# Head 7's output weights split one step sooner on GpSimd, its probability sums moved to GpSimd, low context part last

## The chip, the cores and the metric

The kernel runs on all 8 NeuronCores of one Trainium2 chip. Each core computes a share of the result of its own and exchanges nothing with the others; the time is that of the slowest core, in device microseconds, and the figure compared is the median of several executions. The engines of a core are TensorE (PE, matmuls), VectorE (DVE), ScalarE (ACT), GpSimd (POOL) and SyncE (SP, which issues the transfers here). They run their own instruction streams and meet only at semaphores.

## The reference

The result is the input plus two layers that both act on the layer-normalised input: an ordinary attention with 16 heads of 8, and a second layer with 8 heads of 128 whose value and output projections are mixtures of 8 experts. The change touches only the second layer:

```
gate_v, gate_o = top-2 of 8 sigmoid gates per token and head, normalised
q = einsum(x, q_w); k = einsum(x, k_w)
v = sum over experts e of (x @ v_w[h, e]) * gate_v[h, e]
att = softmax(q @ k.T / sqrt(128))
ctx = att @ v
out = sum over h, e of gate_o[h, e] * (ctx[h] @ o_w[h, e])
```

x is 2 x 1024 x 128 in float32. A core handles 256 queries against the 1024 keys of its batch.

## The kernel before

Matrices that need more precision than one pass gives are held as a high and a low part. A product of two such matrices is then three matmuls into one accumulation: high with high, low with high, high with low (`product`, lines 752 to 756). The high part is a rounding copy on ScalarE, the low part the difference, on GpSimd for weights and on VectorE for the context.

After the first layer comes a loop of eight steps, one for each head h = 0 to 7 (`H2` is 8), and a short last piece. In step s the engines compute scores, exponentials and context of head s, the values of head s + 1, and the outputs of head s - 1. The order of items within a step is written out in `step_order`; every engine walks through the same list and does its part of each item:

- ("S", s, k): scores, two token tiles at a time, on TensorE; ScalarE's exponentials go to `prob`.
- ("V", h, t, half): values for VectorE, four experts of two tiles; VectorE adds them up, weighted, in `v_f`.
- ("A", h, t): the other four experts of tile t, t from 0 to 5, weighted by ScalarE into `prod` (`weigh`, L576) and added by GpSimd (`add_parts`, L401, L404, L408), three tiles at a time.
- ("M", h, t) and ("T", h): score maxima and their transpose.
- ("R", s, k): context products (`context`, L857), then `move_context` on ScalarE (`ctx_hi`, L641) and `split_context` on VectorE (`ctx_lo`, L1187).
- ("N", h): transpose of the probability sums (`turn_sums`, L865), from which VectorE makes the gates `go` (L1166 to L1169).
- ("O", h, half): output products (`outputs`), accumulated by VectorE in `acc` (L1130), 8 instructions a half.

The last step (s = 7) has only

```
return [*scores, post[0], post[1], products[0], post[2], *products[1:]]
```

where post is N, O first half and O second half of head 6, and after it come N, O, O of head 7.

PSUM is handed out by number. Scores, A and T items take turns over three single banks: an item may be filled when the one three before it in that series is freed (`fill`). V, M, N and O items take turns over two double banks: an item waits for the one two before it (`room`).

The probability sums of head s (`p_sum`) add the two wide buffers of exponentials and then fold them twice, three instructions (1024, 512 and 256 columns). For heads 0 to 6 `sum_probs` does them on GpSimd (L418, L421, L422); for head 7 `sum_last` does them on VectorE (L1180 to L1182), queued behind the gates of head 6 and ahead of all output accumulations of head 6. The semaphore `den_ready` releases `turn_sums`.

Output weights of head h come from HBM into the single buffer `raw_o` (SyncE, L311, which waits until the low part of head h - 1 is made), are rounded by ScalarE (`round_o`, L556) and split by GpSimd (`split_o`, L375). In every step but the last `round_o` of head s stands after the fourth scores of step s; in step 7 it stands after the second. `split_o(s)` follows `sum_probs(s)` on GpSimd; for head 7 it is GpSimd's last instruction, after both `add_parts` of head 7.

## Time and profile before

| what | value |
|---|---|
| median of 3 runs | 290.97 us (290.75 to 292.12) |
| profiled execution | 290.81 us |
| its span, slowest core | 289.0 us (all cores 285.4 to 289.0) |
| TensorE busy | 269.4 us (93%) |
| VectorE busy | 218.4 us (76%) |
| ScalarE busy | 159.0 us (55%) |
| GpSimd busy | 156.2 us (54%) |

Busy time of TensorE counts pipelined matmuls and says little of how fast they run. The chain that ended last is 83% TensorE, 7% VectorE and 6% ScalarE. All rows below are of core 4, the slowest, with times from the start of its span.

### The profile page before, as it was taken

To read this page: it belongs to the slowest core of one execution; us is meant where nothing else is said; L and a number is where in the kernel's file an instruction comes from. 1 tells how busy PE (TensorE), PEld (TensorE's weight loads), DVE (VectorE), ACT (ScalarE), POOL (GpSimd) and SP (SyncE) were. 2 spreads that over 40 slices of the span, in tenths; PEclk is the share of its full clock that TensorE was granted. 3 is DMA by queue.
4 is the path that set the end of the run, shared out by engine and by line. 5 is a ranking of instruction groups with operands and counts; after the bars stand their busy time and mean duration, and the time that the engine had idled before them with its cause. 6 is when DMAs were issued, how large, how long until landed. Compare 5 with 4: busy or idle time off the path is not lost.

```text
span 289.0 us, 4571 instructions; the slowest of 8 cores (285.4 to 289.0 us)
## 1 busy us (share of the span) xinstructions
PE 269.4 (93%) x1540; PEld 210.4 (73%) x1540; DVE 218.4 (76%) x623; ACT 159.0 (55%) x386; POOL 156.2 (54%) x113
## 2 busy tenths in 40 slices
PE   7599697999999899999999999999999999999943
PEld 7488475555565556878888888888888888888832
DVE  0855776999867435576887887887887888888685
ACT  1127986887886874563653653653653653553400
POOL 5030437030530454378777778777778777478900
PEclk9799997999999999999999999999999999999987
DMA  7500000001000020211012012012012001002000
GB/s 169 186 3 0 0 0 2 1 2 73 2 0 0 2 74 2 74 73 73 19 57 73 19 58 73 11 63 73 12 63 73 0 3 73 1 2 73 0 0 18
DMA packets 3480, 10.84 MB, mean 37 GB/s; under 512 B 385, under 2 KB 898, under 8 KB 3330
## 3 DMA queue, kind: packets, MB, share of 16 engines
q1 hardware_dynamic: 3168, 10.23, 10.4%
q10 hardware_dynamic: 290, 0.33, 0.6%
q8 instruction: 12, 0.20, 0.3%
q14 instruction: 10, 0.08, 0.1%
HBM read 10.43 MB, written 0.13 MB: 37 GB/s over the span
## 4 chain that ended last, share of the span: by engine, by line
PE 83%; DVE 7%; ACT 6%; DMA 2%; issue 1%; DVEq 0%
PE psum L754 16%; PE psum L756 15%; PE psum L755 15%; PE psum L857 8%; PE psum L920 7%; PE psum L905 6%; PE psum L769 4%; DVE acc L1130 3%; PE psum L818 3%; DMA x_all<-in_x 2%; PE psum L695 2%; ACT q_t L562 2%; PE psum L697 1%; DVE max_pad L1105 1%; ACT q_t L451 1%
## 5 line engine op out<-in xcount | busy, mean ns | idle before, releaser
L576 ACT ACTIVATE prod<-psum,gates 128x128 f32<-128x128 f32 x192 | 54.7, 370 | 51.8 <-PE psum L756 51.8
L1130 DVE SCALAR_TENSOR_TENSOR v_f<-psum,gates,v_f 128x128 f32<-128x128 f32 x256 | 69.6, 342 | 6.5 <-PE psum L756 6.5
L754 PE MATMUL psum<-wv_hi,x_hi 128*128 128x512 f32 x128 | 57.0, 445 | 1.1 <-ACT q_t L562 1.1
L756 PE MATMUL psum<-wv_lo,x_hi 128*128 128x512 f32 x128 | 50.5, 395 | 0.0
L755 PE MATMUL psum<-wv_hi,x_lo 128*128 128x512 f32 x128 | 50.3, 393 | 0.0
L1105 DVE TENSOR_REDUCE max_pad<-psum 128x1 f32<-128x1024 f32 x32 | 38.3, 1215 | 9.5 <-PE psum L769 9.4
L612 ACT ACTIVATE prob<-psum 128x512 f32<-128x512 f32 x64 | 34.6, 597 | 15.3 <-PE psum L920 15.0
L371 POOL TENSOR_TENSOR wv_lo<-raw_v,wv_hi 128x1024 fp32r<-128x1024 f32 x8 | 19.2, 2397 | 38.9 <-ACT wv_hi L542 29.6
L1128 DVE TENSOR_SCALAR v_f<-psum,gates 128x128 f32<-128x128 f32 x64 | 19.5, 347 | 26.2 <-PE psum L756 26.1
L1130 DVE SCALAR_TENSOR_TENSOR acc<-psum,go,acc 128x128 f32<-128x128 f32 x128 | 34.5, 343 | 2.0 <-PE psum L756 2.0
L401 POOL TENSOR_TENSOR part<-prod 128x768 f32<-128x768 f32 x16 | 29.4, 1840 | 11.4 <-ACT prod L576 11.4
L857 PE MATMUL psum<-prob,v_f 128*128 128x256 f32 x128 | 32.5, 379 | 0.0
L754 PEld LDWEIGHTS psum<-wv_hi,x_hi 128*128 128x128 f32 x128 | 24.1, 188 | 7.9 <-DVE go L1169 1.9
L634 ACT ACTIVATE prob<-psum 128x512 f32<-128x512 f32 x32 | 19.2, 604 | 18.7 <-PE psum L756 18.4
L418 POOL TENSOR_TENSOR p_sum<-prob 128x1024 f32<-128x1024 f32 x7 | 17.1, 2444 | 22.3 <-ACT prob L634 16.8
L920 PEld LDWEIGHTS psum<-q_t,k_t 128*128 128x128 f32 x128 | 18.4, 197 | 14.4 <-ACT prob L612 6.3
L756 PEld LDWEIGHTS psum<-wv_lo,x_hi 128*128 128x128 f32 x128 | 24.0, 188 | 5.7
L920 PE MATMUL psum<-q_t,k_t 128*128 128x256 f32 x128 | 25.5, 318 | 2.0 <-ACT q_t L562 1.8
L755 PEld LDWEIGHTS psum<-wv_hi,x_lo 128*128 128x128 f32 x128 | 24.2, 189 | 4.0
L857 PEld LDWEIGHTS psum<-prob,v_f 128*128 128x128 f32 x128 | 23.7, 189 | 3.7
L769 PE MATMUL psum<-k_t,q_t 128*128 128x512 f32 x64 | 22.0, 425 | 1.2 <-ACT k_t L500 0.7
L1157 DVE TENSOR_REDUCE m_pad<-psum 128x1 f32<-128x1024 f32 x16 | 19.5, 1219 | 3.8 <-PE psum L818 3.8
(151 smaller groups left out, 488.5 us busy)
## 6 DMA issues: line engine op xcount, KB each, us to landing
raw_v<-in_wv SPq DMA_DIRECT2D x8, 512.0 KB, 3.2
raw_o<-in_wo SPq DMA_DIRECT2D x8, 512.0 KB, 3.2
wqk_s<-in_wqk SPq DMA_DIRECT2D x1, 1024.0 KB, 9.3
x_all<-in_x SPq DMA_DIRECT2D x2, 256.0 KB, 6.3
w_in_s<-in_w_in ACTq DMA_DIRECT2D x1, 256.0 KB
out<-acc SPq DMA_DIRECT2D x1, 128.0 KB, 1.7
rest_s<-in_rest_in SPq DMA_DIRECT2D x1, 68.5 KB, 6.4
turns_s<-in_turns ACTq DMA_DIRECT2D x1, 64.0 KB, 6.7
```

The lines of the kernel that those rows point to most:

```text
L401: ins = pool.tensor_tensor(part2[:, :, :, :], prod[:, ts, 0:2, :], prod[:, ts, 2:4, :], ALU.add)
L576: ins = act.activation(prod[:, t, e, :], bank[:, e * P:(e + 1) * P], ACT.Copy, scale=gates[:, col:col + 1])
L612: act.activation(prob[:, b % PROBS, k * HALF:(k + 1) * HALF], drain(("beat", b, k)), ACT.Exp, scale=SCALE1).then_inc(st_freed, 1)
L754: pe.matmul(bank, l_hi, r_hi, start=True, stop=False)
L755: pe.matmul(bank, l_lo, r_hi, start=False, stop=False)
L756: return pe.matmul(bank, l_hi, r_lo, start=False, stop=True)
L769: ins = pe.matmul(bank[:, cols], q_t[:, g, j, t * P:(t + 1) * P], k_t[:, g, cols], start=True, stop=True)
L857: ins = pe.matmul(pv[:, 0:QS], v_f[s % 2][:, t, :], prob[:, (2 * s + k // 2) % PROBS, at:at + QS], start=t == 0, stop=t == NT - 1)
L920: ins = pe.matmul(bank[:, c * QS:(c + 1) * QS], k_t[:, g, t * P:(t + 1) * P], q_t[:, g, 2 * k + c, :], start=True, stop=True)
L1105: ins = dve.tensor_reduce(max_pad[:, g, t, j, 0:1], d_at(n), AX_X, ALU.max)
L1128: ins = dve.tensor_scalar(outs[side], src, g, None, ALU.mult)
L1130: ins = dve.scalar_tensor_tensor(out=outs[side], in0=src, scalar=g, in1=outs[side], op0=ALU.mult, op1=ALU.add)
```

## The change

Three edits, all at the end of the program:

1. Head 7's output weights are rounded by ScalarE ahead of ("A", 7, 4) in step 6, not after the second scores of step 7, and split by GpSimd between the two `add_parts` of head 7.
2. `sum_last` on VectorE is gone. GpSimd does `sum_probs(7)` as for the other heads, as its last work.
3. The output products of head 7 take the order high-high, high context with low weights, low context with high weights. They wait for the high part of the context at the start and for the low part only ahead of the third matmul. Three matmuls stay three matmuls.

```diff
--- before.py
+++ after.py
@@ -428,11 +428,13 @@
         for s in range(H2):
             if s + 2 < H2:
                 split_v(s + 2)
+            sum_probs(s)
             if s + 1 < H2:
-                sum_probs(s)
-            split_o(s)
-            for k in range(2 if s + 1 < H2 else 0):
-                add_parts(s + 1, k)
+                split_o(s)
+                add_parts(s + 1, 0)
+                if s + 2 == H2:
+                    split_o(s + 1)
+                add_parts(s + 1, 1)
 
     @block.scalar
     def _(act):
@@ -648,8 +650,10 @@
                     move_output(NG - 1)
                 if item == ("S", s, 1) and s + 2 < H2:
                     round_v(s + 2)
-                if item == (("S", s, NT // 2 - 1) if s + 1 < H2 else ("S", s, 1)):
+                if item == ("S", s, NT // 2 - 1) and s + 1 < H2:
                     round_o(s)
+                if item == ("A", H2 - 1, ACT_TILES - 2):
+                    round_o(H2 - 1)
                 if item == ("R", s, NT // 2 - 1):
                     move_context(s)
                 beside([item])
@@ -748,6 +752,13 @@
             if n == 0:
                 pe.wait_ge(st_freed, ST_SINGLE)
             return d_at(n)
+
+        def product_low_last(bank, l_hi, l_lo, r_hi, r_lo):
+
+            pe.matmul(bank, l_hi, r_hi, start=True, stop=False)
+            pe.matmul(bank, l_hi, r_lo, start=False, stop=False)
+            pe.wait_ge(ctx_split, H2)
+            return pe.matmul(bank, l_lo, r_hi, start=False, stop=True)
 
         def product(bank, l_hi, l_lo, r_hi, r_lo):
 
@@ -866,15 +877,20 @@
             ins.then_inc(d_filled, 1)
 
         def outputs(h, half):
+            last = h == H2 - 1
             if half == 0:
-                pe.wait_ge(ctx_split, h + 1)
+                if last:
+                    pe.wait_ge(ctx_hi_made, h + 1)
+                else:
+                    pe.wait_ge(ctx_split, h + 1)
                 pe.wait_ge(wo_split, h + 1)
             cols = slice(half * HALF, (half + 1) * HALF)
             bank = room(D_AT["O", h, half])
             for t in range(NQ):
                 rows = slice(t * P, (t + 1) * P)
-                ins = product(bank[:, t * HALF:(t + 1) * HALF], ctx_hi[:, rows], ctx_lo[:, rows], wo_hi[h % 2][:, cols],
-                              wo_lo[h % 2][:, cols])
+                ins = (product_low_last if last else product)(
+                    bank[:, t * HALF:(t + 1) * HALF], ctx_hi[:, rows], ctx_lo[:, rows], wo_hi[h % 2][:, cols],
+                    wo_lo[h % 2][:, cols])
             ins.then_inc(d_filled, 1)
 
         def turn_first():
@@ -1170,17 +1186,6 @@
                               ALU.mult).then_inc(d_freed, 1)
             dve.wait_ge(d_freed, n + 1)
 
-        def sum_last():
-
-            h = H2 - 1
-            dve.wait_ge(st_freed, ST_AT["S", h, NT // 2 - 1] + 1)
-
-            dve.wait_ge(d_filled, D_AT["N", h - 1] + 1)
-            slots = [(2 * h + i) % PROBS for i in range(2)]
-            then(dve.tensor_tensor(p_sum[:, :], prob[:, slots[0], :], prob[:, slots[1], :], ALU.add))
-            then(dve.tensor_tensor(p_sum[:, 0:HALF], p_sum[:, 0:HALF], p_sum[:, HALF:WIDE], ALU.add))
-            dve.tensor_tensor(p_sum[:, 0:QS], p_sum[:, 0:QS], p_sum[:, QS:HALF], ALU.add).then_inc(den_ready, 1)
-
         def split_context(s):
 
             dve.wait_ge(ctx_hi_made, s + 1)
@@ -1231,8 +1236,6 @@
                 split_context(s - 1)
             for item in items[len(first):]:
                 beside([item])
-                if item == ("N", H2 - 2):
-                    sum_last()
 
     ctx.close()
```

The orders of the instructions around these places follow, with what each waits for in brackets. On GpSimd, this is the end of its program, as a difference: `wo_lo1` is the low part of head 7's output weights, `part2`, `part1` and `v_f1` belong to `add_parts`.

```order
 L408 TENSOR_TENSOR v_f1<-v_f1,part1 128x384 [waits d_freed,pool_step]
-L401 TENSOR_TENSOR part2<-prod 128x768 [waits st_freed,v_summed]
+L375 TENSOR_TENSOR wo_lo1<-raw_o,wo_hi1 128x1024 [waits wo_hi_made,v_summed]
+L401 TENSOR_TENSOR part2<-prod 128x768 [waits st_freed]
 L404 TENSOR_TENSOR part1<-part2 128x384 [waits part_used]
 L408 TENSOR_TENSOR v_f1<-v_f1,part1 128x384 [waits d_freed,pool_step]
-L375 TENSOR_TENSOR wo_lo1<-raw_o,wo_hi1 128x1024 [waits wo_hi_made,v_summed]
-L1237 UNCONDITIONAL_BRANCH
+L418 TENSOR_TENSOR p_sum<-prob 128x1024 [waits d_filled,st_freed,v_summed]
+L421 TENSOR_TENSOR p_sum<-p_sum 128x512 [waits prob_summed]
+L422 TENSOR_TENSOR p_sum<-p_sum 128x256 [waits pool_step]
```

The split moved ahead of the second `add_parts`, and three sums came in at the end.

On ScalarE, from the copy of head 7's maxima (`q_hi`) on: `prod` is the weighting of A items, `wo_hi1` the rounding of head 7's output weights, `ctx_hi` the context copy of head 6. Before:

```order
L581 ACTIVATE q_hi<-psum 1x256 [waits st_filled]
L576 ACTIVATE prod<-psum,gates 128x128 [waits part_used,st_filled]
L576 ACTIVATE prod<-psum,gates 128x128 x3
L576 ACTIVATE prod<-psum,gates 128x128 [waits part_used,st_filled]
L576 ACTIVATE prod<-psum,gates 128x128 x3
L641 ACTIVATE ctx_hi<-psum 128x256 [waits ctx_split,pv_used]
L634 ACTIVATE prob<-psum 128x512 [waits st_filled,prob_summed,pv_used]
L634 ACTIVATE prob<-psum 128x512 [waits st_filled]
L556 ACTIVATE wo_hi1<-raw_o 128x1024 [waits d_filled,ro_loaded]
L634 ACTIVATE prob<-psum 128x512 [waits st_filled,prob_summed,pv_used]
```

and now:

```order
L583 ACTIVATE q_hi<-psum 1x256 [waits st_filled]
L558 ACTIVATE wo_hi1<-raw_o 128x1024 [waits d_filled,ro_loaded]
L578 ACTIVATE prod<-psum,gates 128x128 [waits part_used,st_filled]
L578 ACTIVATE prod<-psum,gates 128x128 x3
L578 ACTIVATE prod<-psum,gates 128x128 [waits part_used,st_filled]
L578 ACTIVATE prod<-psum,gates 128x128 x3
L643 ACTIVATE ctx_hi<-psum 128x256 [waits ctx_split,pv_used]
L636 ACTIVATE prob<-psum 128x512 [waits st_filled,prob_summed,pv_used]
L636 ACTIVATE prob<-psum 128x512 [waits st_filled]
```

The rounding moved from between the exponentials of head 7 to ahead of the eight weightings of ("A", 7, 4) and ("A", 7, 5), the context copy and all exponentials of head 7.

On TensorE, the start of head 7's output products, behind the two transposes of its sums. Before:

```order
L865 MATMUL psum<-ident,p_sum 128x128
L754 MATMUL psum<-wo_hi1,ctx_hi 128x512 [waits d_freed,wo_split,ctx_split]
L755 MATMUL psum<-wo_hi1,ctx_lo 128x512
L756 MATMUL psum<-wo_lo1,ctx_hi 128x512
```

and now:

```order
L876 MATMUL psum<-ident,p_sum 128x128
L758 MATMUL psum<-wo_hi1,ctx_hi 128x512 [waits d_freed,wo_split,ctx_hi_made]
L759 MATMUL psum<-wo_lo1,ctx_hi 128x512
L761 MATMUL psum<-wo_hi1,ctx_lo 128x512 [waits ctx_split]
```

The wait for the low part moved from the first matmul to the third, which also is now the one that reads it.

## Rows read from the trace of the kernel before

**Rows 1.** The page's head.

```profile
span 289.0 us, 4571 instructions; the slowest of 8 cores (285.4 to 289.0 us)
```

**Rows 2.** Chain that ended last, core 4: start us, us, what.

```profile
270.48 1.50 DVE p_sum L1180
...
272.00 2.76 DVE p_sum L1181
...
279.48 0.34 DVE ctx_lo L1187
```

**Rows 3.** Timeline of VectorE: start us, us, engine, line, operation, count [idle before].

```profile
269.53 0.43 DVE L1166 TENSOR_REDUCE psum<-psum 128x2 f32<-128x256 f32 x1 [2.08 <-PE psum L865]
...
270.21 0.17 DVE L1169 TENSOR_TENSOR go<-gates,psum 128x16 f32<-128x16 f32 x1
...
282.54 4.35 DVE L1130 SCALAR_TENSOR_TENSOR acc<-psum,go,acc 128x128 f32<-128x128 f32 x16 [1.98 <-PE psum L756]
```

**Rows 4.** Timeline of TensorE, from 269 us.

```profile
269.12 0.38 PE L865 MATMUL psum<-ident,p_sum 128*128 128x128 f32 x2
...
269.25 0.48 PE L754 MATMUL psum<-wo_hi,ctx_hi 128*128 128x512 f32 x1
...
270.49 0.39 PE L756 MATMUL psum<-wo_lo,ctx_hi 128*128 128x512 f32 x1
...
272.97 2.75 PE L857 MATMUL psum<-prob,v_f 128*128 128x256 f32 x12
...
277.43 0.41 PE L865 MATMUL psum<-ident,p_sum 128*128 128x128 f32 x2 [1.71 <-DVE acc L1130]
...
279.87 0.50 PE L754 MATMUL psum<-wo_hi,ctx_hi 128*128 128x512 f32 x1 [2.02 <-DVE ctx_lo L1187]
```

**Rows 5.** Timeline of GpSimd, from 254 us.

```profile
254.73 2.44 POOL L418 TENSOR_TENSOR p_sum<-prob 128x1024 f32<-128x1024 f32 x1 [5.53 <-issue]
...
258.62 0.74 POOL L422 TENSOR_TENSOR p_sum<-p_sum 128x256 f32<-128x256 f32 x1
...
261.64 1.85 POOL L401 TENSOR_TENSOR part<-prod 128x768 f32<-128x768 f32 x1
...
264.67 1.00 POOL L408 TENSOR_TENSOR v_f<-v_f,part 128x384 f32<-128x384 f32 x1
...
270.97 3.24 POOL L375 TENSOR_TENSOR wo_lo<-raw_o,wo_hi 128x1024 fp32r<-128x1024 f32 x1
```

**Rows 6.** Timeline of ScalarE, from 262 us.

```profile
262.64 1.14 ACT L576 ACTIVATE prod<-psum,gates 128x128 f32<-128x128 f32 x4 [2.57 <-PE psum L756]
...
265.58 1.14 ACT L576 ACTIVATE prod<-psum,gates 128x128 f32<-128x128 f32 x4 [1.80 <-PE psum L756]
...
266.60 0.40 ACT L641 ACTIVATE ctx_hi<-psum 128x256 fp32r<-128x256 f32 x1
...
268.37 1.05 ACT L556 ACTIVATE wo_hi<-raw_o 128x1024 fp32r<-128x1024 f32 x1
...
269.31 1.08 ACT L634 ACTIVATE prob<-psum 128x512 f32<-128x512 f32 x2
```

**Rows 7.** SyncE's queue at 261 us, and the landing of all raw_o transfers.

```profile
261.74 0.33 SPq L311 DMA_DIRECT2D raw_o<-in_wo  x1
...
DMA to landing us min/median/max: 3.1/3.2/3.3
```

**Rows 8.** Tiles p_sum and raw_o: durations ns min/median/max.

```profile
L418 POOL TENSOR_TENSOR p_sum<-prob x7: 2431/2444/2456, 124.8 to 254.7; 128x1024 f32<-128x1024 f32 x7
...
L375 POOL TENSOR_TENSOR wo_lo<-raw_o,wo_hi x8: 2374/2386/3237, 129.3 to 271.0; 128x1024 fp32r<-128x1024 f32 x8
```

**Rows 9.** Windows: busy us of each engine (x count), granted clock, DMA share, GB/s.

```profile
44.00:46.00 2.00, 0.91 (x4) 0.92 (x5) 0.72 (x1) 1.09 (x4) 1.94 (x2) 0.71 0.00 0
...
94.00:96.00 2.00, 0.94 (x6) 0.65 (x6) 0.00 (x0) 1.94 (x6) 0.00 (x0) 1.00 0.00 0
...
280.00:282.00 2.00, 2.00 (x6) 1.56 (x7) 0.50 (x3) 0.00 (x0) 0.00 (x0) 0.58 0.00 0
```

## The prediction

> **What bounds the kernel now.** The span is 289.0 us on the slowest core, and the profiled execution took 290.81 us, so 1.81 us lie outside the span [rows 1]; the median of the runs is 290.97 us, 0.16 us more. TensorE is the bound of the body, and the change doesn't touch the body. All edits act after about 260 us, in the last two head steps. So I read the chain of waits backwards from the end, then each engine's timeline from 254 us on.
>
> The chain leaves TensorE at the last scores and goes to VectorE: the first probability sum of the last head starts at 270.48 and takes 1.50 us, the second takes 2.76 us, and the split of the context follows only at 279.48 [rows 2]. The reader should see that everything VectorE does between 270.48 and 282.54 stands in one queue: sums of head 7 (4.7 us), 16 output accumulations of head 6 (4.35 us), context split, gates. Then it waits 1.98 us for the products of head 7, and 16 accumulations (4.35 us) finish the kernel [rows 3]. TensorE meanwhile has nothing to do: the 12 context matmul passes end at 272.97 + 2.75 = 275.72, the transposes of the sums start at 277.43, after 1.71 us idle, and the products at 279.87, after 2.02 us idle [rows 4]. GpSimd is finished at 270.97 + 3.24 = 274.21 [rows 5].
>
> **The change part by part.** I name the heads 6 and 7 (the last). "O" are the output products, "A4" and "A5" ScalarE's last two tiles of value weighting for head 7.
>
> *Head 7's rounding moves ahead of A4 on ScalarE.* Its input raw_o is loaded by a transfer issued at 261.74, and the eight such transfers took 3.1 to 3.3 us [rows 7]: it lands at 261.74 + 3.2 = 264.94. Before, ScalarE started A4 at 262.64, A5 at 265.58 and the high part of context 6 at 266.60 [rows 6]. Now A4, A5, that context copy and the four exponentials all queue behind a wait until 264.94. The rounding then holds ScalarE for the distance to its successor, 269.31 - 268.37 = 0.94: A4 starts at 265.9, A5 at 266.9 (distance 266.60 - 265.58 = 1.02), the context copy at 267.95, ending at 268.35, which is 1.35 us later than 267.00. The exponentials run from 268.35 in steps of about 0.5; but TensorE has three banks for scores, and they are freed by A4, A5 and the first exponential. The third fill can start at 268.1 and the fourth, which needs the first exponential's bank, at 269.0. The fourth ends 0.75 later, so the transposes of head 6's sums move from 269.12 [rows 4] to 269.75: TensorE loses 0.6 us. The last exponential ends near 270.5, against 269.31 + 1.08 = 270.39 before: the rounding is no longer between them, which gives most of the delay back.
>
> *GpSimd.* The split of head 7's output weights goes ahead of the second half of the value sums. It waits for the rounding, 264.94 + 1.05 = 266.0, and GpSimd is free at 264.67 + 1.00 = 265.67 [rows 5], so it idles 0.4 us. The split takes 2.39 us [rows 8], to 268.4. The second value sums need A5, done at 268.1: no wait. They take the distance 261.64 to 265.67, 4.03 us, to 272.5 [rows 5]; that is 1.6 us later than before. The context products that use them follow O(6, second half) and begin at 272.97 + about 0.5 = 273.4 (below), so this delay is hidden by 0.9 us; without that cover it would be paid in full. Then come the three probability sums: in head 6 they took 258.62 + 0.74 - 254.73 = 4.63 us [rows 5]. Their start is ruled by GpSimd's own queue, since the exponentials end 2 us earlier. So the sums are ready at 272.55 + 4.63 = **277.2**.
>
> *VectorE.* Three sums of 270.48 to 275.22 are gone. Gates of head 6: transposes at 269.75, reduction 0.41 later, and 270.38 - 269.53 = 0.85 for the gates [rows 3], done at 271.0. O(6, first half) takes TensorE 270.49 + 0.39 - 269.25 = 1.63 us [rows 4], from 269.9 to 271.5; two context matmuls and O(6, second half), which needs the gates to have freed its bank (271.0), end by 273.5. Accumulations: 271.6 to 273.8 and 273.8 to 276.0. The context ends at 273.4 + 2.75 = 276.15, its high part is copied by 276.6 (0.40), its low part by 277.0 (0.34 of it before the next VectorE work). Both are ready ahead of the sums at 277.2.
>
> *The products.* The sums' transposes come first in TensorE's order, 0.1 after the release: 277.3, and O(7) 0.13 behind (269.25 - 269.12) [rows 4]: 277.45, against 279.87 before, **2.4 us earlier**. The edit "low part last" is worth 0 on this path, as the low part is ready 0.4 us before it can be used; the cover is the sums' lateness. If the sums came at once it would be worth up to 0.34. Four waits that are already satisfied are taken at nothing; their bound from above is 4 times the 0.1 that I allow for a release.
>
> *TensorE's clock.* Between 280 and 282 the granted clock was 0.58 of full: the level fell from 2.4 to 1.2 GHz after 4.15 us (275.72 to 279.87) with only two transposes in it [rows 4, 9]. The first half of O(7) then took 282.54 - 279.87 = 2.67 us to VectorE's start. Now TensorE idles 276.15 to 277.3, about 1.1 us. In the stretch 94 to 96 it was busy only 0.94 of 2 us and stayed at full clock; in 44 to 46, busy 0.91 after another thin stretch, it fell to 0.71 [rows 9]. I take the clock as kept: 1.63 + 0.13 = 1.76 us, **0.9 us less**. VectorE starts at 277.45 + 1.76 = 279.2 instead of 282.54. The gates of head 7 are done at 277.3 + 0.41 + 0.85 = 278.6, not late. The 16 accumulations stay 4.35 us.
>
> Sum: 2.4 + 0.9 = 3.3 us. 290.81 - 3.3 = 287.5; the median stands 0.16 higher, so I forecast **287.6 us**.
>
> **Where a rule of the skill speaks.** VectorE's sum of 512 columns took 2.75 us while the one of 1024 took 1.49, and GpSimd's split beside them took 3.24 instead of 2.39 [rows 2, 5, 8]: each held the other up. The Trainium skill, page "Perfetto Trace Analysis", section "Optimizing Scalar/DVE Operations", says that VectorE and GpSimd share an SBUF read port, so that moving work between them may gain nothing. By that rule the time would be that of rival 2. The page "SBUF — State Buffer", section "Who interferes with whom", limits it to VectorE instructions with two SBUF inputs (or a two-port mode). That agrees with the rows: the seven GpSimd sums beside accumulations from PSUM took 2.43 to 2.46 us [rows 8].
>
> **The rivals.**
> 1. *The clock falls anyway*, as in 44 to 46 [rows 9]. The first half of O(7) takes 2.67 again, so 0.9 is lost: 288.5 to 288.7. For it: all cores are not at the same point when it falls, and the slowest counts. Against: the 1.1 us idle stretch is between dense matmuls. Chance 0.16.
> 2. *GpSimd's sums are held up by VectorE* as in [rows 5]. At 3.24 - 2.39 = 0.85 for each of three sums, ready 2.55 later, and the clock then also falls: VectorE starts at 282.6, so 290.9, no change. Against: no two-input SBUF work of VectorE is left in that stretch. Chance 0.05.
> 3. *ScalarE's wait bites more than I count.* If the bank delays cost TensorE 2 us rather than 0.6, context ends at 277.5, its high part at 277.9, and O(7) starts with the high part at 278.0, its low part by 278.4: gain 2.7, 288.1 to 288.3. Chance 0.06.
> 4. *Slower: raw_o lands late.* Now the landing rules ScalarE, GpSimd's split, value sums and sums, each moved one for one. The gain is gone when it lands 3.3 us later, 6.5 us after issue, and 0.5% is lost at 8 us; say 8.5 us, 292.8. All eight took 3.1 to 3.3 [rows 7], so 0.03.
> 5. *No visible change*, because another core's end, not this tail, decides. Against: the span is that of a core whose end is this chain. 0.03.
>
> **How the numbers follow.** Forecast 0.67. A change within 0.5% (1.45 us) is about what a measurement of this kernel can't tell from none. Forecast, rivals 1 and 3 are faster by more: 0.89. Rivals 2 and 5 make 0.08. Slower 0.03. The range: at the low end, the sums ready 0.4 earlier and a run spread of 0.3% (0.8) give 286.4; at the high end, rival 1 at 288.7 with spread, 289.2.
>
> **What the profile afterwards would show.** ScalarE: idle well over 4 us ahead of the rounding, which starts near 265.0; A4 at 265.9; context copy near 268. GpSimd: split at about 266.0 with 2.39 us, three sums from 272.6 to 277.2 with 2.44, 1.29 and 0.74. TensorE: transposes of the last sums released by GpSimd at 277.3 and the six products at 0.23 us distance, clock 1.00. VectorE: 16 accumulations of head 7 start near 279.2. It would be wrong if the last accumulations start after 281, if the clock shows below 1.00 after 277, or if GpSimd's last sums take clearly over 4.6 us; and the model of the banks is wrong if the transposes of head 6's sums start more than 0.3 us from 269.75.

## The result and the profile after

The changed kernel takes 287.24 us in the median (286.4 to 288.8), the kernel before 290.86 beside it (289.75 to 292.12). The ratio is 0.9875, with a 95% interval of 0.9836 to 0.9914: faster by 3.6 us (2.5 to 4.8), where 287.6 us and 3.3 us were forecast. Ratios here and below leave out executions in which the cores of one die ran at a lower clock throughout. The profiled execution took 286.95 us; its slowest core is core 6.

```profile
span 285.1 us, 4570 instructions; the slowest of 8 cores (281.9 to 285.1 us)
```

The chain that ended last of that core (start us, us, what) answers to [rows 2]:

```profile
272.05 2.44 POOL p_sum L418
...
274.56 1.27 POOL p_sum L421
...
275.87 0.77 POOLq L1240
...
276.69 0.44 PE psum L876 x2
...
278.65 1.71 DVE acc L1146 x7
```

VectorE's sums and its context split are gone from it. What stands there now is GpSimd (the last sum is booked on its queue, "POOLq", 0.77 us), then TensorE's transposes, then the accumulations. Cores start their last part at different times, since their clocks differ in the body: this core copies the maxima of head 7 at 259.06, core 4 of the kernel before did so at 259.70, read in the same way from ScalarE's timeline. I therefore measure **the tail**, on each core: from the start of that copy (`q_hi<-psum`, head 7) to the issue of the output transfer. On this core it is 283.03 - 259.06 = 23.97 us, on core 4 before 286.92 - 259.70 = 27.22 us. That is 3.25 us; the other 0.61 us of the 3.86 us between the two profiled executions (290.81, 286.95) is, but for 0.03 us, the earlier start of the tail, 0.64 us. No edit acts ahead of that point, so I don't count it for the change. Over the eight cores the tail was 27.00 to 27.95 us before (mean 27.38) and is 23.88 to 24.12 us now (mean 24.01): 3.37 us less. Times "in the tail" below count from that copy.

ScalarE's timeline answers to [rows 6]:

```profile
259.06 0.37 ACT L583 ACTIVATE q_hi<-psum 1x256 fp32r<-1x256 f32 x1 [0.45 <-PE psum L836]
264.43 1.06 ACT L558 ACTIVATE wo_hi<-raw_o 128x1024 fp32r<-128x1024 f32 x1 [5.00 <-DMA raw_o<-in_wo]
265.40 2.15 ACT L578 ACTIVATE prod<-psum,gates 128x128 f32<-128x128 f32 x8
267.39 0.43 ACT L643 ACTIVATE ctx_hi<-psum 128x256 fp32r<-128x256 f32 x1
```

The copy of the maxima, then a wait of 5.00 us for the transfer (issued at 261.07, so 3.36 us before the rounding starts), the rounding, both weightings in one run, and the context copy of head 6 at 8.33 us in the tail instead of 6.90.

GpSimd's timeline answers to [rows 5]:

```profile
264.00 1.02 POOL L408 TENSOR_TENSOR v_f<-v_f,part 128x384 f32<-128x384 f32 x1
265.63 2.38 POOL L375 TENSOR_TENSOR wo_lo<-raw_o,wo_hi 128x1024 fp32r<-128x1024 f32 x1 [0.61 <-ACT wo_hi L558]
267.97 1.84 POOL L401 TENSOR_TENSOR part<-prod 128x768 f32<-128x768 f32 x1
...
270.98 1.00 POOL L408 TENSOR_TENSOR v_f<-v_f,part 128x384 f32<-128x384 f32 x1
272.05 2.43 POOL L418 TENSOR_TENSOR p_sum<-prob 128x1024 f32<-128x1024 f32 x1
...
275.91 0.72 POOL L422 TENSOR_TENSOR p_sum<-p_sum 128x256 f32<-128x256 f32 x1
```

0.61 us idle ahead of the split, which takes 2.38 us and not 3.24, then no gap until the last sum ends at 276.63.

TensorE's and VectorE's timelines answer to [rows 4] and [rows 3]:

```profile
269.18 0.38 PE L876 MATMUL psum<-ident,p_sum 128*128 128x128 f32 x2
...
273.04 2.75 PE L868 MATMUL psum<-prob,v_f 128*128 128x256 f32 x12
276.69 0.44 PE L876 MATMUL psum<-ident,p_sum 128*128 128x128 f32 x2 [0.90 <-POOL p_sum L422]
276.88 0.48 PE L758 MATMUL psum<-wo_hi,ctx_hi 128*128 128x512 f32 x1
...
278.12 0.39 PE L761 MATMUL psum<-wo_hi,ctx_lo 128*128 128x512 f32 x1
```

```profile
269.60 0.43 DVE L1182 TENSOR_REDUCE psum<-psum 128x2 f32<-128x256 f32 x1 [1.32 <-PE psum L876]
...
271.09 4.38 DVE L1146 SCALAR_TENSOR_TENSOR acc<-psum,go,acc 128x128 f32<-128x128 f32 x16 [0.64 <-PE psum L767]
276.24 0.42 DVE L1192 TENSOR_TENSOR ctx_lo<-psum,ctx_hi 128x256 fp32r<-128x256 f32 x1 [0.77 <-ACT ctx_hi L643]
...
278.65 4.35 DVE L1146 SCALAR_TENSOR_TENSOR acc<-psum,go,acc 128x128 f32<-128x128 f32 x16 [0.64 <-PE psum L761]
```

TensorE waits 0.90 us for GpSimd's last sum and runs the six products of the first half without a gap; VectorE starts on them at 278.65, 1.77 us after the first product. The window shows the clock:

```profile
276.00:278.00 2.00, 1.31 (x7) 1.13 (x8) 1.19 (x4) 0.21 (x1) 0.64 (x1) 1.00 0.00 0
```

### The profile page after: what moved, and what is told of

It is laid out like the page before. It is cut to its first block, busy times and chain, and to the rows that moved or that the text cites. A ratio compares the mean times of both kernels' runs of the same rounds, so it can differ in the third digit from the quotient of the medians.

```text
span 285.1 us, 4570 instructions; the slowest of 8 cores (281.9 to 285.1 us)
## 1 busy us (share of the span) xinstructions
PE 268.2 (94%) x1540; PEld 209.2 (73%) x1540; DVE 214.3 (75%) x620; ACT 158.9 (56%) x386; POOL 159.7 (56%) x116
## 4 chain that ended last, share of the span: by engine, by line
PE 77%; ACT 6%; DVE 5%; POOL 4%; issue 4%; DMA 3%; POOLq 0%; DVEq 0%; ACTq 0%
PE psum L765 14%; PE psum L767 14%; PE psum L766 13%; PE psum L936 7%; PE psum L868 7%; PE psum L921 6%; PE psum L780 4%; PE psum L829 2%; PE psum L699 2%; ACT q_t L564 2%; DMA x_all<-in_x 2%; POOL p_sum L418 2%; PE psum L701 2%; DVE acc L1146 1%; DVE max_pad L1121 1%
## 5 line engine op out<-in xcount | busy, mean ns | idle before, releaser
L371 POOL TENSOR_TENSOR wv_lo<-raw_v,wv_hi 128x1024 fp32r<-128x1024 f32 x8 | 19.2, 2398 | 39.0 <-ACT wv_hi L544 29.7
L418 POOL TENSOR_TENSOR p_sum<-prob 128x1024 f32<-128x1024 f32 x8 | 19.5, 2438 | 22.4 <-ACT prob L636 16.8
L636 ACT ACTIVATE prob<-psum 128x512 f32<-128x512 f32 x32 | 19.2, 608 | 18.5 <-PE psum L767 18.1
L936 PEld LDWEIGHTS psum<-q_t,k_t 128*128 128x128 f32 x128 | 18.2, 195 | 14.4 <-ACT prob L614 5.9
```

The source lines that it names most:

```text
L418: ins = pool.tensor_tensor(p_sum[:, :], prob[:, slots[0], :], prob[:, slots[1], :], ALU.add)
L936: ins = pe.matmul(bank[:, c * QS:(c + 1) * QS], k_t[:, g, t * P:(t + 1) * P], q_t[:, g, 2 * k + c, :], start=True, stop=True)
```

## The experiments

Lines in the diffs are against the kernel that each names. A "..." marks lines left out. Ratios are to the kernel before on the same chip, with their 95% intervals. e5, e6, e9, e10 and e11 were executed once each, so they are read by their tails alone.

**e1: without the early split.** Edits 2 and 3 alone.

```diff
-                if item == ("A", H2 - 1, ACT_TILES - 2):
+                if item == ("S", H2 - 1, 1):
                     round_o(H2 - 1)
...
+            if s + 1 == H2:
+                split_o(s)
             sum_probs(s)
             if s + 1 < H2:
                 split_o(s)
                 add_parts(s + 1, 0)
-                if s + 2 == H2:
-                    split_o(s + 1)
                 add_parts(s + 1, 1)
```

> The changed kernel without its first edit: head 7's rounding stands after the second exponentials of head 7 again and its split on GpSimd after both value sums, still ahead of the probability sums. I read the tail, from the start of ScalarE's copy of head 7's maxima to the issue of the output transfer (27.0 to 28.0 us by core before, 23.9 to 24.1 with the change). If GpSimd's queue sets the end, the sums are ready at 11.2 (value sums done) + 2.4 + 4.7 = 18.3 us instead of 17.6, and the tail is 24.7 us, about 287.9 us in all. The rival, that TensorE's later context products set it, wants a shorter tail than 24.0, since the context then ends at 16.0 instead of 16.7: 23.3 us, 286.6 us. The third, that only the removal of VectorE's sums counts and the place of the split is idle, wants 24.0.

Measured: tail 24.57 or 24.58 us on seven cores, 25.41 us on core 7; ratio 0.9935 (0.9912 to 0.9959). GpSimd and TensorE on core 3, the slowest:

```profile
270.98 1.01 POOL L408 TENSOR_TENSOR v_f<-v_f,part 128x384 f32<-128x384 f32 x1
272.06 2.40 POOL L375 TENSOR_TENSOR wo_lo<-raw_o,wo_hi 128x1024 fp32r<-128x1024 f32 x1
274.41 2.41 POOL L418 TENSOR_TENSOR p_sum<-prob 128x1024 f32<-128x1024 f32 x1
...
278.25 0.72 POOL L422 TENSOR_TENSOR p_sum<-p_sum 128x256 f32<-128x256 f32 x1
```

```profile
279.02 0.44 PE L876 MATMUL psum<-ident,p_sum 128*128 128x128 f32 x2 [2.20 <-POOL p_sum L422]
279.21 0.48 PE L758 MATMUL psum<-wo_hi,ctx_hi 128*128 128x512 f32 x1
```

Copy of the maxima here: 260.79. The sums are ready at 278.97 - 260.79 = 18.18 us, 0.6 us later than with the change, and the tail is 0.56 us longer although the context ends earlier (16.03 us in the tail, 16.73 with the change). GpSimd's queue sets the end, as the first theory has it (24.7 us). The idle stretch of TensorE is 2.20 us now, and on core 7 alone the clock fell after it, which made the first half of the products 0.82 us longer. Windows of core 7:

```profile
278.00:280.00 2.00, 1.98 (x7) 1.66 (x8) 0.78 (x3) 0.00 (x0) 0.00 (x0) 0.68 0.00 0
280.00:282.00 2.00, 2.00 (x6) 1.58 (x5) 1.19 (x5) 0.00 (x0) 0.00 (x0) 0.50 0.00 0
```

The ratio is worth 1.9 us where the tails say 2.7 (mean 24.68 against 27.38). In the profiled execution core 3 started its tail at 260.79, later than any core of the other two kernels; e10 and e6, which share the changed kernel's code ahead of the last steps but for a transfer in e10, have such late starts too (260.72 and 260.37). What the rest of the program does differently from run to run is no part of the edit, and I leave that gap open.

**e2: the early split alone,** on the kernel before.

```diff
-                if item == (("S", s, NT // 2 - 1) if s + 1 < H2 else ("S", s, 1)):
+                if item == ("S", s, NT // 2 - 1) and s + 1 < H2:
                     round_o(s)
+                if item == ("A", H2 - 1, ACT_TILES - 2):
+                    round_o(H2 - 1)
...
-            split_o(s)
-            for k in range(2 if s + 1 < H2 else 0):
-                add_parts(s + 1, k)
+            if s + 1 < H2:
+                split_o(s)
+                add_parts(s + 1, 0)
+                if s + 2 == H2:
+                    split_o(s + 1)
+                add_parts(s + 1, 1)
```

> The kernel before with the first edit alone: rounding and split of head 7 early, sums of head 7 still on VectorE. They now lie beside GpSimd's second value sums (SBUF work too) and start after the gates, about 11.5 us into the tail. If the two engines hold each other up whatever GpSimd does, the three sums take 4.0 to 4.7 us as before, the context split comes at 20.0 to 20.9 us, and the tail is 27.0 to 28.5 us: 290.5 to 291.5 us in all, nothing gained. If only the weight split caused the hold-up, the sums take about 2.7 us and the tail is 25.6 to 26.4 us, 289.3 us.

Measured: tail 25.39 to 26.71 us (mean 25.98); ratio 0.9962 (0.9942 to 0.9983). VectorE and GpSimd of core 1:

```profile
270.54 1.49 DVE L1185 TENSOR_TENSOR p_sum<-prob 128x1024 f32<-128x1024 f32 x1
272.07 1.39 DVE L1186 TENSOR_TENSOR p_sum<-p_sum 128x512 f32<-128x512 f32 x1
273.49 0.42 DVE L1187 TENSOR_TENSOR p_sum<-p_sum 128x256 f32<-128x256 f32 x1
```

```profile
271.03 1.88 POOL L408 TENSOR_TENSOR v_f<-v_f,part 128x384 f32<-128x384 f32 x1
```

Neither theory fits. The engines still hold each other up, as the first had it, but less: GpSimd's addition of 384 columns takes 1.88 us beside VectorE's sum instead of 1.01, and VectorE's sum of 512 columns takes 1.39, where it took 2.75 us beside the 2.39 us split. The hold-up is nearly as long as what is left of the other engine's instruction, and GpSimd's instructions are shorter here. GpSimd's addition starts at 271.03, when VectorE's sum has 1.00 us to go, and takes 0.87 us longer; in the kernel before, the split started with 1.01 us of that sum to go (270.97) and took 0.85 us longer. For VectorE's sum of 512 columns no run has an undisturbed time; an estimate on the line through 0.42 us (256 columns) and 1.49 us (1024) is 0.78. By it that sum is held up for 0.6 us here, with 0.84 us of GpSimd's addition to go, and was for 2.0 us before, with 2.21 us of the split to go. The three sums take 273.91 - 270.54 = 3.37 us, between my two figures, and the tail, 25.98 us in the mean, lies in the second theory's range; the first said that nothing would be gained. The first product comes at 19.2 to 19.7 us in the tail instead of 20.17. TensorE's idle stretch ahead of the last transposes shrinks from 1.71 to 0.28 us on core 1, the one ahead of the products stays at 2.02, and the clock falls later or not at all: VectorE starts 1.98 us after the first product in the mean of the cores, against 2.65 before. The tail falls by 1.40 us, half of it by the earlier product and half by the clock.

**e3: without the third edit** (the old order of the products).

```diff
-            last = h == H2 - 1
+            last = False
```

> The changed kernel without its third edit: head 7's products in the old order, waiting for the low part of the context at the start. My account prices the edit at nothing, as the low part is ready 0.4 us before the transposes of the sums: tail 24.0 us, 287.2 us. The rival, that the later wait is worth the length of the low part's making, wants 24.3 to 24.4 us.

Measured: tail 23.81 to 24.33 us (mean 24.02, with the edit 24.01, though both vary by core with the landing); ratio 0.9877 (0.9854 to 0.9900). The edit is worth nothing here, as priced.

**e4: TensorE kept busy in the kernel before.**

```diff
+            if h == H2 - 1:
+                for _ in range(12):
+                    pe.transpose(psum[:, 0:P], ident[:, :], ident[:, :])
             pe.wait_ge(den_ready, h + 1)
...
             if half == 0:
+                if h == H2 - 1:
+                    for _ in range(14):
+                        pe.transpose(psum[:, 0:P], ident[:, :], ident[:, :])
                 pe.wait_ge(ctx_split, h + 1)
```

> The kernel before with 26 idle transposes on TensorE in the two gaps of the tail (12 ahead of the last sums' transposes, 14 ahead of head 7's products), into a bank that nothing reads any more. It changes no wait, only whether TensorE works. If the clock term of my sum is right, the granted clock stays at full, the distance from the first product of head 7 to VectorE's start falls from 2.1 to 3.1 us to 1.77 us on every core, and the tail is 26.3 us on all (27.0 to 28.0 before), about 289.9 us in all. If the slow products had another cause, the tail stays at 27.0 to 28.0 us.

Measured: tail 26.34 or 26.35 us on all eight cores (mean before 27.38); ratio 0.9970 (0.9949 to 0.9990). TensorE and a window of core 1:

```profile
274.54 1.47 PE L864 MATMUL psum<-ident 128*128 128x128 f32 x12
276.41 0.41 PE L868 MATMUL psum<-ident,p_sum 128*128 128x128 f32 x2 [0.40 <-DVE acc L1136]
276.66 1.69 PE L875 MATMUL psum<-ident 128*128 128x128 f32 x14
278.85 0.50 PE L754 MATMUL psum<-wo_hi,ctx_hi 128*128 128x512 f32 x1 [0.50 <-DVE ctx_lo L1193]
```

```profile
280.00:282.00 2.00, 1.88 (x9) 1.20 (x7) 1.36 (x6) 0.00 (x0) 0.00 (x0) 1.00 0.00 0
```

The first product starts at 20.17 us in the tail on every core, as before, so no wait moved. Only the clock did: granted 1.00 where [rows 9] have 0.58, and VectorE starts 1.79 us after the first product. The clock term is shown: 1.03 us in the mean, 0.87 on the core of the prediction (27.22 to 26.35).

**e5: the transfer lands later.** The changed kernel with one transfer more ahead of it.

```diff
             wait(sp, wo_split, h)
+            if h == H2 - 1:
+                sp.dma_start(raw_v[:, :], wv[h]).then_inc(rv_loaded, 16)
             sp.dma_start(raw_o[:, :], wo[h]).then_inc(ro_loaded, 16)
```

> The changed kernel with one more transfer of 512 KB (into the value weights' buffer, which nothing reads any more) ahead of the transfer of head 7's output weights, so that these land later. The earlier trace shows such a transfer moving for about 1.7 us. If the landing rules ScalarE, GpSimd's split, value sums and probability sums in a row, all of it shifts one for one: the rounding starts about 6.3 us into the tail instead of 5.4, or up to 7.1, and the tail (copy of head 7's maxima to issue of the output transfer; 24.0 us with the change) grows by the same amount as the start of the rounding, to 25.0 to 25.8 us. The rival, that ScalarE's wait has slack, wants 24.0 whatever the landing.

Measured in one execution (291.16 us, no less than the median of the kernel before on that chip, 291.16), by core, start of the rounding in the tail and tail (5.40 and 24.01 in the mean with the change): 6.59 and 25.18, 6.64 and 25.25, 6.67 and 25.26, then 7.16 and 26.69, 7.38 and 26.52, 7.81 and 26.42, 8.09 and 27.26, 8.50 and 28.01. The first three follow one for one: 1.2 to 1.3 us later and longer. So does the core at 7.81, but the other four pay 0.5 to 0.9 us more than the landing, which both theories missed. Core 1 shows why, on ScalarE, TensorE and in the windows:

```profile
264.61 1.06 ACT L560 ACTIVATE wo_hi<-raw_o 128x1024 fp32r<-128x1024 f32 x1 [6.79 <-DMA raw_o<-in_wo]
```

```profile
266.75 0.39 PE L767 MATMUL psum<-q_hi,xs_hi 128*128 128x256 f32 x1 [1.89 <-ACT prod L580]
...
267.10 0.28 PE L769 MATMUL psum<-q_lo,xs_hi 128*128 128x256 f32 x1
267.21 0.28 PE L767 MATMUL psum<-q_hi,xs_hi 128*128 128x256 f32 x1
...
268.31 0.41 PE L769 MATMUL psum<-q_lo,xs_hi 128*128 128x256 f32 x1
268.52 0.41 PE L767 MATMUL psum<-q_hi,xs_hi 128*128 128x256 f32 x1
```

```profile
266.00:268.00 2.00, 1.19 (x7) 0.98 (x8) 0.00 (x0) 2.00 (x9) 2.00 (x1) 0.98 0.00 0
268.00:270.00 2.00, 2.00 (x10) 2.00 (x10) 0.42 (x1) 1.51 (x4) 1.96 (x2) 0.50 0.00 0
```

ScalarE's wait keeps the score banks from TensorE, which idles 1.89 us, its clock falls from 2.4 to 1.2 GHz at 268, and the scores of head 7 run at 0.21 us a matmul instead of 0.12. The context then ends after GpSimd's sums (20.03 and 19.34 us in the tail) and sets the end. The windows of the other three cores that paid more (0, 3 and 5, idle for 2.82, 3.22 and 2.11 us) show the same fall, to 0.50 or 0.51. Cores 4, 6 and 7 idled 1.32 to 1.40 us at that place and kept the level. But core 2, at 7.81, idled longer than cores 1 and 5 and kept it as well:

```profile
268.63 0.39 PE L767 MATMUL psum<-q_hi,xs_hi 128*128 128x256 f32 x1 [2.54 <-ACT prod L580]
```

```profile
268.00:270.00 2.00, 1.31 (x8) 1.10 (x9) 0.08 (x1) 2.00 (x9) 2.00 (x1) 1.00 0.00 0
```

So the length of the idle stretch alone doesn't decide; what else does, no run here shows.

**e6: one fold less,** on the changed kernel: `den_ready` after the fold of 512 columns, four transposes, a reduction of 512 columns.

```diff
+            if s == H2 - 1:
+                pool.tensor_tensor(p_sum[:, 0:HALF], p_sum[:, 0:HALF], p_sum[:, HALF:WIDE], ALU.add).then_inc(den_ready, 1)
+                return
...
-            for t in range(NQ):
-                ins = pe.transpose(bank[:, t * P:(t + 1) * P], p_sum[:, t * P:(t + 1) * P], ident[:, :])
+            sides = 2 if h == H2 - 1 else 1
+            for t in range(NQ):
+                for j in range(sides):
+                    at = (t * sides + j) * P
+                    ins = pe.transpose(bank[:, at:at + P], p_sum[:, j * QS + t * P:j * QS + (t + 1) * P], ident[:, :])
...
```

> The changed kernel without GpSimd's last fold of head 7's sums (256 columns, 0.72 us and 0.08 to its successor): TensorE transposes four blocks instead of two and VectorE's reduction takes 512 columns. If GpSimd's queue sets the end, sums are ready at 16.8 us of the tail instead of 17.6, but the context copy ends at 17.15 and the products then wait for that: they start at 17.3 instead of 17.85 and the tail is 23.5 us instead of 24.0. If the gates become the bound instead (longer reduction behind the context split), VectorE starts later than 1.9 us after the first product and the tail is 23.7 to 24.0.

Measured: tail 23.18 to 23.45 us (mean 23.31), products from 17.03 to 17.30 us, VectorE 1.76 to 1.78 us later. The landing varies, so the fair comparison is e8 below, the changed kernel on the same chip with its rounding at the same time (5.29 and 5.30 us): the sums are ready 0.80 us earlier (16.70 against 17.50) and the tail is 0.59 us shorter (23.31 against 23.90). The other 0.2 us go to the two more transposes: with four of them the first product comes 0.47 us after the sums (e7), with two 0.25 us (e9). GpSimd's queue is the end's bound also from this side, and the gates are not. It is so only just: the context ends at 16.65 us and its high part at 17.07, 0.09 us ahead of the first product, so a still shorter queue would gain nothing without an earlier context.

**e7 and e8: early load and one fold less, beside the changed kernel again.**

```diff
+            if h == H2 - 1:
+                break
             wait(sp, wo_split, h)
             sp.dma_start(raw_o[:, :], wo[h]).then_inc(ro_loaded, 16)
+            if h == H2 - 3:
+                sp.wait_ge(wv_split, H2)
+                sp.dma_start(raw_v[:, :], wo[H2 - 1]).then_inc(rv_loaded, 16)
...
+            raw = raw_v if h == H2 - 1 else raw_o
...
+            if h == H2 - 1:
+                act.wait_ge(rv_loaded, 16 * (H2 + 1))
...
```

The lines of e6 come on top.

> A version meant to beat both: the fold of the run before is left out, and head 7's output weights are loaded early into the value weights' buffer, which is free from the split of head 7's value weights on, so ScalarE rounds them without a wait. Then ScalarE's weightings come as early as in the kernel before, the transposes of head 6's sums are back at 9.4 us of the tail, the context ends at 16.0, the sums are ready at 16.2, the products start at 16.7, and the tail is 22.8 to 22.9 us, 1.15 us less than with the change: about 286.1 us in all. If the landing was no cost, the tail is that of the fold alone, 23.5 us.

> The changed kernel once more, on the same chip as the version meant to beat it. Tail 23.9 to 24.1 us on all cores, about 287.2 us; 1.0 to 1.2 us more than the version with the early load and one fold less.

Measured: e7 tail 22.87 to 22.92 us, ratio 0.9832 (0.9804 to 0.9860), median 286.38 us. e8 tail 23.77 to 24.03 us (mean 23.90), ratio 0.9880 (0.9853 to 0.9907), median 287.78 us. The version beats both, by 1.01 us of tail; the two intervals overlap by a little, so the tails, which agree within 0.05 us over eight cores, carry that statement. GpSimd and TensorE of core 1 (copy of the maxima at 259.11):

```profile
264.09 1.00 POOL L414 TENSOR_TENSOR v_f<-v_f,part 128x384 f32<-128x384 f32 x1
265.17 2.39 POOL L381 TENSOR_TENSOR wo_lo<-raw_v,wo_hi 128x1024 fp32r<-128x1024 f32 x1
...
274.10 1.27 POOL L428 TENSOR_TENSOR p_sum<-p_sum 128x512 f32<-128x512 f32 x1
```

```profile
275.43 0.66 PE L892 MATMUL psum<-ident,p_sum 128*128 128x128 f32 x4 [0.28 <-POOL p_sum L428]
275.84 0.48 PE L771 MATMUL psum<-wo_hi,ctx_hi 128*128 128x512 f32 x1
```

No gap on GpSimd, and TensorE waits 0.28 us for it.

**e9: the early load alone,** on the changed kernel.

```diff
+            if h == H2 - 3:
+                sp.wait_ge(wv_split, H2)
+                sp.dma_start(raw_v[:, :], wo[H2 - 1]).then_inc(rv_loaded, 16)
...
```

> The changed kernel with head 7's output weights loaded early into the value weights' buffer, all three folds on GpSimd. If the last transfer's landing costs 0.6 us of GpSimd's idling and nothing else in the end, the sums are ready at 17.0 to 17.1 us of the tail instead of 17.5 to 17.6 and the tail is 23.4 to 23.5 us instead of 23.8 to 24.1, equal on all cores, since the differences between cores come from the landing. The rival, that the later context products on TensorE were the cost, wants a gain as large as theirs, 0.7 us: 23.2 to 23.3 us.

Measured: tail 23.45 to 23.50 us (mean 23.48), sums ready at 17.05 to 17.11 us, context ended at 16.03. GpSimd and TensorE of core 4 (copy of the maxima at 255.95):

```profile
272.27 0.73 POOL L428 TENSOR_TENSOR p_sum<-p_sum 128x256 f32<-128x256 f32 x1
```

```profile
273.06 0.44 PE L886 MATMUL psum<-ident,p_sum 128*128 128x128 f32 x2 [1.08 <-POOL p_sum L428]
```

The sums are ready 0.53 us earlier than with the change and the tail is 0.53 us shorter. The landing costs the change that, GpSimd's idling and nothing else; the 0.7 us of TensorE's later context cost nothing.

**e10: e7 without the third edit.**

```diff
-            last = h == H2 - 1
+            last = False
```

> The version with the early load and one fold less (tail 22.9 us), with the third edit undone: the low part of the context is waited for at the start again. There the sums come first, at 16.3 us, and the transposes end at 16.7, while the low part starts to be made at 16.5 and is there at 16.9: the cover that made the edit worthless in the changed kernel is gone. The products should start at 16.9 to 17.0 us instead of 16.74, the tail be 23.0 to 23.2 us. If the edit is worth nothing anywhere, 22.9.

Measured: tail 23.12 to 23.15 us (mean 23.14) against 22.87 to 22.92 (mean 22.89), products from 16.96 us against 16.71 to 16.76. With its cover gone the edit is worth 0.24 us.

**e11: the third edit alone,** on the kernel before.

```diff
+            last = h == H2 - 1
             if half == 0:
-                pe.wait_ge(ctx_split, h + 1)
+                if last:
+                    pe.wait_ge(ctx_hi_made, h + 1)
+                else:
+                    pe.wait_ge(ctx_split, h + 1)
...
-                ins = product(bank[:, t * HALF:(t + 1) * HALF], ctx_hi[:, rows], ctx_lo[:, rows], wo_hi[h % 2][:, cols],
-                              wo_lo[h % 2][:, cols])
+                ins = (product_low_last if last else product)(
+                    bank[:, t * HALF:(t + 1) * HALF], ctx_hi[:, rows], ctx_lo[:, rows], wo_hi[h % 2][:, cols],
+                    wo_lo[h % 2][:, cols])
```

> The kernel before with the third edit alone. TensorE's products of head 7 may start as soon as the second bank of head 6's outputs is freed, at 19.8 us of the tail instead of 20.17 after the low part. If only the waits matter, everything after it comes 0.35 us earlier: tail 26.7 to 27.6 us by core against 27.0 to 28.0 before, 290.5 us in all. The rival: the third matmul waits for the low part just the same and the gain is 0.1 or less.

Measured: tail 26.64 to 27.27 us (mean 26.87), first product at 19.93 us against 20.17. The waits gave 0.24 us and not 0.35; the other 0.27 of the 0.51 us between the means lies behind the first product, where VectorE starts after 2.39 us in the mean and not 2.65. As e4 ties that distance to the clock, I put it down to when the clock fell on each core.

## Why the prediction was right, point by point

With the tails of e4, e1 and the change the gain splits in steps, each a mean or the value shared by the cores on which the clock held: the clock alone 27.38 to 26.35, **1.03 us**; VectorE's sums to GpSimd 26.35 to 24.57, **1.78 us**; the early split 24.57 to 24.01, **0.56 us**; low part last 24.02 to 24.01, **0.0 us**. Together 3.37 us. e1 has the low part last as well, but there the low part is ready at 16.90 us and the first product comes at 18.42, so it is worth nothing in that step either. With the mean of all cores of e1 (24.68), 0.11 us move from the second step to the third. The steps hold in this order only.

- *The landing.* Put at 264.94 for core 4, 5.24 us in the tail; the rounding started at 5.37 (5.26 to 5.52 on the eight cores). 0.1 us late.
- *ScalarE.* The context copy of head 6 came 1.43 us later in the tail; 1.35 was said. The transposes of head 6's sums came at 10.12 us; 10.05 was said. The account of the three banks held.
- *The context.* This is the step that missed. I let it move by "about 0.5" us to 13.7 in the tail, though the same text had TensorE lose 0.6; it started at 13.98 and ended at 16.73, 0.28 us later than said. Part of that is the late landing, 0.13 us. TensorE idled 0.90 us and not 1.1. It cost nothing, as the sums came later still.
- *GpSimd.* Sums ready at 17.57 us against 17.5 (277.2 less 259.70). e6 and e9 move this one term, by 0.80 and 0.53 us, and the end follows by 0.59 (0.2 go to two more transposes) and 0.53. This was the term that carried the forecast, and it held. That it held within 0.1 us was in part luck: the split started at 6.57 us and not at 6.3 (266.0), 0.27 us late, as the landing was late and the rounding's end reached GpSimd 0.14 us after it; the forecast's round-ups on the way to the three sums (272.4 became 272.55) and sums of 4.58 us instead of 4.63 took most of it back.
- *Hold-up between VectorE and GpSimd.* In the changed kernel the last three sums took 2.43, 1.27 and 0.72 us, as in the earlier steps [rows 8], and rival 2 didn't come. e2 shows the hold-up where both work on SBUF. The Trainium skill, page "SBUF — State Buffer", section "Who interferes with whom", has it that a VectorE instruction with two SBUF inputs contends with GpSimd's reads, that the shared ports are an exclusive lock, and that the order of issue decides who waits. The four hold-ups worked out at e2, two of them in the kernel before, agree with that: each engine was held up for what was left of the other's instruction, less 0.1 to 0.25 us. What no run separates is how much of the 1.78 us comes from the end of this hold-up and how much from the work taken off VectorE's queue. An estimate: without a hold-up the sum of 512 columns takes 0.78 us and not 2.76, VectorE's queue ends 2.0 us earlier, and the first product could start at 20.17 - 2.0 = 18.2 us in the tail, where e1 has 18.42. Sums that stay on VectorE with GpSimd at rest beside them might have done as well as moving them; that was not tried.
- *The products.* First product at 17.82 us in the tail; 17.75 was said. VectorE 1.77 us behind it; 1.76 was said. VectorE started 1.76 or 1.77 us behind the first product on all eight cores, so the clock fell on none and rival 1 didn't come. The forecast argued this from one thin stretch in which the level held against one in which it fell; e3 and e8, with 0.88 to 0.93 us of idling, add sixteen cores on which it held (VectorE 1.76 or 1.77 us behind the first product on each). It fails not far beyond: with 2.20 us of idling one core of eight fell in e1, and in e5 one fell after 1.89 us.
- *Low part last.* Priced at 0 on this path with a cover of 0.4 us and at up to 0.34 without. The low part was ready at 276.24 + 0.42 = 276.66, 0.22 us ahead of the first product: the cover was half of what was said. The 0.34 us of the forecast is the distance to VectorE's next instruction; in e10 the low part ends at 16.90 us, 0.42 us after its start, and the product follows at 16.96. e3 gives 0 and e10, where the cover is gone, 0.24.
- *Rival 4* was mis-sized. It let the gain go only when the transfer lands 3.3 us later. In e5 a landing 3.1 us later made the tail 28.01 us, longer than the mean before, since the clock falls in the wait: the price was one for one on the three cores with 1.2 to 1.3 us and on one more, and higher on four.
- *The total.* 3.3 us were forecast, the tails give 3.37 in the mean and 3.25 between the two profiled cores. The medians differ by 3.62 us and the profiled executions by 3.86; what goes beyond the tails, 0.25 and 0.61 us, lies ahead of them, where no edit acts. The range was not summed evenly: its low end takes 0.8 us for the spread, its high end 0.5; 287.24 us lies inside either way.

The forecast never said what each edit is worth alone. e1 and e2 show that they overlap: the early split alone gives 1.4 us and on top of the moved sums 0.56, as with the sums gone from VectorE it finds no hold-up and a fallen clock on one core only, and has GpSimd's queue to shorten.

## What to carry to other kernels

When two engines work on the same memory, price an instruction by what the other does beside it, not by its shape: VectorE's sum of 512 columns took 2.76 us beside GpSimd's split, GpSimd's own only 1.27 us beside VectorE's work on PSUM. A sum that looks quicker on one engine can be better moved, when it is held up there and the engine that gives it up has work queued behind it. Follow the last buffer's transfer as one link of the chain, and see which banks the waiting engine keeps from TensorE, since an idle TensorE pays a second time by its clock. An edit that hides behind a longer wait is worth nothing until that wait is shortened; then try it again.

## What was not expected of the hardware

- The hold-up between VectorE and GpSimd had nearly the length of what was left of the other's instruction: 512 columns took 2.75 us beside a split with 2.21 us to go and 1.39 us in e2 beside an addition with 0.84 us to go.
- The length of an idle stretch between dense matmuls did not by itself decide whether TensorE's level fell. In e5 it fell after 1.89, 2.11, 2.82 and 3.22 us and held after 1.32 to 1.40 us on three cores and after 2.54 us on one; in e1 it fell on one core of eight after 2.20 us and held on the others. After 0.88 to 0.93 us it fell on none of 24 cores.
- Behind another transfer of 512 KB, issued 0.37 us earlier, the rounding that waits for the second one started 4.20 to 6.09 us after its issue, by core (e5); for one transfer alone it was 3.22 to 3.48 us in the changed kernel.
